# A conv-preact token-attention kernel: the importance of the picked pixels by matmul instead of by gather, and one scatter a slot over eight slots

### Which function is being tuned?

```python
# x: (32, 32, 110, 110) float32; _L0_conv_ref gets _gn(x) and its result is added to x
y = conv(x, conv_w, 7x7, dilation 5, one output channel)
imp = sigmoid(gelu(batchnorm(y)))                     # one number a pixel
xs = x * imp
_, idx = top_k(imp.reshape(B, -1), 192)               # 192 pixels an image
idx = sort(idx)
tokens = take(xs, idx) + make_pos(H * H, C)[idx]      # (B, 192, 32)
t2 = transformer_layer(tokens)                        # 8 heads, two norms, 64 wide feed-forward
xf = xs.at[idx].set(t2)                               # all other pixels keep x * imp
```

### What does the change do?

The importance of the picked pixels is no longer gathered from DRAM: one-hot rows times the three bf16 parts of the importance, on TensorE, give the importance rows of the picked pixels, and VectorE picks the column by a masked product and a sum. For that the splitting on GpSimd moves ahead of the picking (slots 62 to 64, from 83 to 85) and takes the unmasked importance; VectorE then masks the three parts instead of the one. Picking is done in two halves, in two slots. GpSimd issues two gathers a slot over eight slots (three before), and one scatter a slot over eight slots (two a slot over four before).

```diff
--- before.py
+++ after.py
@@ -79,7 +79,6 @@
         row_cols = take(H, 2)
         first_chunk = take(128, NB)
         tab_base = take(HALF, 8)
-        imp_base = take(HALF, 8)
         bones_f = take(128, 128)
         blk = sb("blk", [128, 128], fp16)
         bones = sb("bones", [128, 128], bf16)
@@ -135,11 +134,12 @@
         cs = sb("cs", [H, NB, 112], bf16)
         hot_a = eq_cg[:].rearrange("p a b j -> p (a b j)")[:, 0:NB * K].rearrange("p (b k) -> p b k", k=K)
         hot = sb("hot", [H, NB, K], bf16)
-        im = ce
+        left = sb("left", [H, NB, H])
         parts = sb("parts", [H, 3, NB, H], bf16)
         col = sb("col", [HALF, 8])
-        pixf = sb("pixf", [HALF, 3, 8])
-        idx = sb("idx", [HALF, 2, 3, 8], u32)
+        pixf = sb("pixf", [HALF, 2, 8])
+        idx = sb("idx", [HALF, 2, 2, 8], u32)
+        picked = left[0:HALF]
         tok_x = sb("tok_x", [HALF, 2, 8, C])
         tok_pos = sb("tok_pos", [HALF, 8, C])
         tok_imp = sb("tok_imp", [HALF, 8])
@@ -209,13 +209,13 @@
         tot_ok = raised("tot_ok")
         off_ok = raised("off_ok")
         hot_ok = raised("hot_ok")
-        pick_ok = raised("pick_ok")
-        pick_rd = raised("pick_rd")
-        im_ok = raised("im_ok")
+        split_ok = raised("split_ok")
+        pick_ok = raised("pick_ok", 2)
+        pick_rd = raised("pick_rd", 2)
         part_ok = raised("part_ok")
         parts_w = raised("parts_w", 1, 16)
         idx_ok = raised("idx_ok")
-        tok_in = raised("tok_in", 1, 24 * 16)
+        tok_in = raised("tok_in", 1, 16 * 16)
         diag_ok = raised("diag_ok")
         rep_ok = raised("rep_ok")
         tok_ok = raised("tok_ok")
@@ -272,8 +272,8 @@
         TAPS, SUM = (10, 17, 25, 31), (15, 20, 28, 32)
         GELU, IMP_OUT, FLAT, SEARCH, IMP_IN = 33, 35, 38, 40, 58
         MASKS, SCANS, RANKS, HOT, PICK, INDEX = 65, 66, 68, 70, 72, 72
-        GATHER, GATHERS = 74, (3, 3, 3, 3, 3, 3, 3, 3)
-        REST, SPLIT, PARTS_OUT = 74, (83, 84, 85), 87
+        GATHER, GATHERS = 74, (2, 2, 2, 2, 2, 2, 2, 2)
+        SPLIT, REST, PARTS_OUT = (62, 63, 64), 75, 87
         EMBED, PROJECT, SCORES = 82, 86, 87
         MIX, NORM, FEED, NORM2 = 114, 115, 118, 120
         SCATTER, BACK, IMPB = 122, 127, (123, 127, 135, 142)
@@ -431,7 +431,7 @@
             def imp_out(g):
                 sp.wait_ge(imp_ok, upto(imp_ok, g))
                 if g >= 2:
-                    sp.wait_ge(tok_in, upto(tok_in, g - 2))
+                    sp.wait_ge(flat_in, upto(flat_in, g - 2))
                     sp.wait_ge(imp_in, upto(imp_in, g - 2))
                 sp.dma_start(imp_rows[g % 2], ge[:]).then_inc(imp_w, 16)
 
@@ -444,7 +444,8 @@
 
             def imp_load(g):
                 if g:
-                    sp.wait_ge(im_ok, upto(im_ok, g - 1))
+                    sp.wait_ge(hot_ok, upto(hot_ok, g - 1))
+                    sp.wait_ge(split_ok, upto(split_ok, g - 1))
                 sp.dma_start(imp[:], imp_rows[g % 2]).then_inc(imp_in, 16)
 
             def parts_out(g):
@@ -588,16 +589,19 @@
                 mm(tr[0:H, OFFS:OFFS + 8], tri, tot[:], start=True, stop=True)
                 mm(tr[0:H, TOTS:TOTS + 8], ones[0:H, 0:H], tot[:], start=True, stop=True).then_inc(off_ok, 1)
 
-            def pick(g):
-                pe.wait_ge(hot_ok, upto(hot_ok, g))
+            def pick(g, half):
+                if half == 0:
+                    pe.wait_ge(hot_ok, upto(hot_ok, g))
+                    pe.wait_ge(split_ok, upto(split_ok, g))
                 for p in range(2):
                     for sem, value in sc_read[p][-1:]:
                         pe.wait_ge(sem, value)
-                    sc_read[p].append((pick_rd, upto(pick_rd, g)))
-                for half in range(2):
-                    for b in range(NB):
-                        last = mm(sc[0:HALF, half, 112 * b:112 * b + 112], hot[:, b, HALF * half:HALF * half + HALF],
-                                  cs[:, b, :], start=True, stop=True)
+                    sc_read[p].append((pick_rd, upto(pick_rd, g, half)))
+                for b in range(NB):
+                    rows = hot[:, b, HALF * half:HALF * half + HALF]
+                    mm(sc[0:HALF, 0, 112 * b:112 * b + 112], rows, cs[:, b, :], start=True, stop=True)
+                    for n in range(3):
+                        last = mm(sc[0:HALF, 1, H * b:H * b + H], rows, parts[:, n, b, :], start=n == 0, stop=n == 2)
                 last.then_inc(pick_ok, 1)
 
             def moments_spread(g):
@@ -765,8 +769,8 @@
                 for g, n in at(s, SCORES, U):
                     if n in value_at:
                         (values_turn if value_at[n][1] else values)(g, value_at[n][0])
-                for g, n in at(s, PICK):
-                    pick(g)
+                for g, n in at(s, PICK, 2):
+                    pick(g, n)
                 for g, n in at(s, FEED + 1):
                     feed_in(g)
                 for g, n in at(s, EMBED + 1):
@@ -985,27 +989,28 @@
             def split(g, n):
 
                 if n == 0:
-                    pool.wait_ge(im_ok, upto(im_ok, g))
+                    pool.wait_ge(imp_in, upto(imp_in, g))
                     if g:
                         pool.wait_ge(parts_w, upto(parts_w, g - 1))
+                        pool.wait_ge(idx_ok, upto(idx_ok, g - 1))
+                whole = left if n else imp
                 if n < 2:
-                    link(gp.tensor_copy(parts[:, n], im[:]))
-                    link(gp.tensor_tensor(im[:], im[:], parts[:, n], ALU.subtract))
+                    link(gp.tensor_copy(parts[:, n], whole[:]))
+                    link(gp.tensor_tensor(left[:], whole[:], parts[:, n], ALU.subtract))
                 else:
-                    gp.tensor_copy(parts[:, 2], im[:]).then_inc(part_ok, 1)
+                    gp.tensor_copy(parts[:, 2], left[:]).then_inc(split_ok, 1)
 
             def gather(g, n):
                 if n == 0:
                     pool.wait_ge(idx_ok, upto(idx_ok, g))
                     for i in range(4):
                         pool.wait_ge(tab_w[i], upto(tab_w[i], (U * g + U - 1 - i) // 4))
-                    pool.wait_ge(imp_w, upto(imp_w, g))
                     if g:
                         pool.wait_ge(tok_ok, upto(tok_ok, g - 1))
                     if g >= 2:
                         pool.wait_ge(t2_ok, upto(t2_ok, g - 2))
-                k, kind = n // 3, n % 3
-                dst, src = ((tok_x[:, g % 2, k, :], table[g]), (tok_imp[:, k:k + 1], imp_flat[g % 2]), (tok_pos[:, k, :], pos))[kind]
+                k, kind = n // 2, n % 2
+                dst, src = ((tok_x[:, g % 2, k, :], table[g]), (tok_pos[:, k, :], pos))[kind]
                 gp.indirect_dma_start(dst, None, src, bass.IndirectOffsetOnAxis(ap=idx[:, g % 2, kind, k:k + 1], axis=0)
                                       ).then_inc(tok_in, 16)
 
@@ -1055,12 +1060,13 @@
                 gp.tensor_tensor(lo, lo, rep[:, shift], ALU.add)
                 return gp.tensor_tensor(hi, hi, rep[:, shift], ALU.add)
 
-            def scatter(g, b, s):
-                pool.wait_ge(t2_ok, upto(t2_ok, g))
-                for k in (b, NB + b):
-                    (next_turn if k < NB else next_back)(s)
-                    gp.indirect_dma_start(table[g], bass.IndirectOffsetOnAxis(ap=idx[:, g % 2, 0, k:k + 1], axis=0),
-                                          rb[:, k, :], None).then_inc(scat[b], 16)
+            def scatter(g, n, s):
+                if n == 0:
+                    pool.wait_ge(t2_ok, upto(t2_ok, g))
+                b, k = n // 2, n // 2 + NB * (n % 2)
+                next_turn(s)
+                gp.indirect_dma_start(table[g], bass.IndirectOffsetOnAxis(ap=idx[:, g % 2, 0, k:k + 1], axis=0),
+                                      rb[:, k, :], None).then_inc(scat[b], 16)
 
             for w in (imp_b, y7, zrow, k_b):
                 gp.memset(w[:], 0.0)
@@ -1086,13 +1092,13 @@
                     norm_last(2, 3, ra).then_inc(t1_ok, 1)
                 for g, n in at(s, GATHER, len(GATHERS)):
                     for j, k in enumerate(range(sum(GATHERS[:n]), sum(GATHERS[:n + 1]))):
-                        (next_turn, next_back, next_count)[j](s)
+                        (next_turn, next_count)[j](s)
                         gather(g, k)
                 for g, n in at(s, NORM2 + 1):
                     pool.wait_ge(v2_ok, upto(v2_ok, g))
                     link(norm_last(5, 6, rb))
                     gp.tensor_tensor(rb[:], rb[:], tok_x[:, g % 2], ALU.add).then_inc(t2_ok, 1)
-                for g, n in at(s, SCATTER, 4):
+                for g, n in at(s, SCATTER, 2 * NB):
                     scatter(g, n, s)
                 for k in range(3):
                     for g, n in at(s, SPLIT[k]):
@@ -1165,8 +1171,6 @@
                 v.tensor_copy(tb[:], tr[0:H, THR:THR + NB]).then_inc(small_rd, 1)
                 dve.wait_ge(small_rd, upto(small_rd, g, TOPK_STEPS))
```

(43 more changed lines are left out.)

### What does the profiler show before the change?

The page is one execution under the profiler, slowest core; times in us unless marked ns, Lnnn a source line. Parts: engine busy times, 40 slices in busy tenths (PEclk is TensorE's granted clock), DMA queues, the critical chain, the costliest instruction groups (busy, mean ns, idle before and its releaser), DMA issues.

```text
span 1225.6 us, 21628 instructions
## 1 busy us (share of the span) xinstructions
PE 971.3 (79%) x6440; PEld 762.4 (62%) x6440; DVE 835.0 (68%) x2114; ACT 774.3 (63%) x1899; POOL 631.8 (52%) x851
## 2 busy tenths in 40 slices
PE   3986865689888988898889889986786786488676
PEld 2765643577667766776678667865664565366544
DVE  5345776488558967896879677976694676455644
ACT  2545644486547786877688768875866575267543
POOL 4333316632665368546854576557516655562352
PEclk8998988799879999999899999998987589699855
DMA  9998977555566989898989888965453555436778
GB/s 244 314 264 227 272 210 180 146 159 157 133 156 184 266 217 237 236 291 208 233 238 274 228 238 227 265 187 143 132 169 98 132 154 151 123 98 195 212 221 269
DMA packets 176252, 247.82 MB, mean 202 GB/s; under 512 B 65512, under 2 KB 71912, under 8 KB 176136
## 3 DMA queue, kind: packets, MB, share of 16 engines
q1 hardware_dynamic: 167944, 244.03, 71.9%
q0 software_dynamic: 8192, 2.40, 1.5%
HBM read 124.53 MB, written 121.80 MB: 201 GB/s over the span
## 4 chain that ended last, share of the span: by engine, by line
PE 38%; DVE 20%; ACT 12%; issue 9%; DMA 9%; another core or an unknown queue 6%; POOL 5%; SPq 1%; ACTq 0%; DVEq 0%; POOLq 0%
PE cv L527 10%; PE sc L646 7%; PE pp L659 4%; PE xb L511 4%; PE tr L561 3%; DVE res L1350 3%; ACT wgt L843 3%; PE ib L574 2%; ACT pr L872 2%; PE ms L675 2%; DMA table<-xt 2%; DMA X<-in_x 2%; DVE stats L1126 2%; DMA tok_pos<-in_pos,idx 2%
## 5 line engine op out<-in xcount | busy, mean ns | idle before, releaser
L527 PE MATMUL cv<-X,w_conv 128*128 128x330 f32 (+1 forms) x1024 | 302.2, 422 | 11.6 <-issue 5.9
L527 PEld LDWEIGHTS cv<-X,w_conv 128*128 128x128 f32 x1024 | 193.3, 203 | 45.9 <-issue 12.1
L843 ACT ACTIVATE wgt<-ib,eps_col,mom 128x440 f32<-128x440 f32 (+1 forms) x256 | 177.6, 701 | 46.3 <-DVE res L1350 22.0
L1145 DVE TENSOR_SCALAR_CACHE_REDUCE junk<-flat,th 128x379 bf16<-128x379 f32 x200 | 120.6, 603 | 115.3 <-ACT th L829 89.3
L511 PE MATMUL xb<-cst,X 128*110 128x128 f32 x900 | 153.7, 297 | 48.8 <-ACT xt L809 28.3
L646 PE MATMUL sc<-k_b,qm 128*128 128x192 f32 x768 | 172.2, 353 | 16.2 <-DVE pixf L1245 7.3
L1046 POOL TENSOR_SCALAR res<-res,mom 128x440 f32<-128x440 f32 (+1 forms) x152 | 96.0, 634 | 171.0 <-DVE res L1350 169.3
L1350 DVE SCALAR_TENSOR_TENSOR res<-tr,mom,wgt 128x440 f32<-128x440 f32 (+1 forms) x192 | 122.2, 641 | 71.4 <-PE tr L561 31.0
L809 ACT COPY xt<-xb 110x512 f32<-110x512 f32 x225 | 131.6, 585 | 58.9 <-PE xb L511 30.7
L872 ACT ACTIVATE pr<-sc,least 128x192 f32<-128x192 f32 x384 | 137.1, 415 | 31.0 <-DVE least L1314 18.6
L659 PE MATMUL pp<-cst,pr 128*96 128x128 f32 x768 | 122.5, 284 | 33.6 <-ACT pt L883 25.4
(11 more groups left out here) (170 smaller groups left out, 1534.2 us busy)
## 6 DMA issues: line engine op xcount, KB each, us to landing
table<-xt SPq DMA_DIRECT2D x240, 224.0 KB
rt<-table SPq DMA_DIRECT2D x240, 224.0 KB
out<-res SPq DMA_DIRECT2D x320, 137.5 KB
X<-in_x SPq DMA_DIRECT2D x64, 412.5 KB, 6.4
X<-in_x SPq DMA_DIRECT2D x64, 343.8 KB, 6.5
conv_rows<-cvr SPq DMA_DIRECT2D x64, 188.0 KB
y<-conv_rows SPq DMA_DIRECT2D x64, 165.4 KB
out<-res SPq DMA_DIRECT2D x64, 68.8 KB
```

What stands on the lines that cost most here:

```text
L527: last = mm(cv[:, 0:CUT[half]], w_conv[:, 4 * q + z], X[:, m % XI, at0:at0 + CUT[half]], start=z == 0, stop=z == 3)
L843: last = A(wgt[:, n % 2, at0:at0 + w], ib[:, at0:at0 + w], ACT.Identity, scale=mom[:, NB * g + b, 2:3], bias=eps_col[:, 1:2])
```

### How fast was the old version?

| what | value |
|---|---|
| time, median of 3 | 1160.03 us (1159.58 to 1165.3) |
| profiled execution, its span | 1225.6 us (another execution than the three timed ones) |
| busy: TensorE, its weight loads | 79%, 62% |
| busy: VectorE, ScalarE, GpSimd | 68%, 63%, 52% |
| mean granted TensorE clock | 0.884 |
| GpSimd waits for VectorE's `res` (L1350) | 169.3 us |
| chain of waits: longest part | TensorE, 38% of the span |

### What was predicted before the run?

No engine alone was taken to bound the kernel, but a chain of waits among TensorE, VectorE, ScalarE and GpSimd. 1160 - 20 - 5 + 14 + 4 = 1153 us, stated as 1152, 8 times in 10 between 1131 and 1174.

### Faster or slower?

Change in run time: -0.38%.

The kernel after takes 1155.93 us (median of 20 runs; before 1160.22 us, median of 20), ratio 0.9962 with a 95% interval of 0.9944 to 0.9981: 4.4 us less (0.0038 x 1160). The profiled execution of after took 1164.79 us with a span of 1163.0 us.

What follows compares the result with a forecast made beforehand.

Steps and rivals of the forecast that it cites:

- The likeliest case: Whole kernel: faster by over 0.5%, chance 0.53; within 0.5% had 0.17, slower by over 0.5% had 0.30.
- 25 us won and 18 us lost: Path time: 20 and 5 us saved on GpSimd's gathers, against 14 us added on VectorE and 4 us on TensorE.
- The prediction's own other case: Slack absorbs GpSimd's lag in gather slots, only additions count: 1178 us; slower by over 0.5% had chance 0.30.
- a quarter of GpSimd's 78 us: Gather slots: 64 importance gathers, 1.22 us each, make GpSimd fall behind; a quarter on the path, 20 us saved.
- 5 us for the last group: Last group of images: 5 us more saved by fewer gathers, as little else fills its slots.
- VectorE's additions: Picking slots: masked products, sums and further products, 5.1 us per group, 41 us in all, 14 us on the path.
- TensorE's 24 matmuls a group: Picking slots: added matmuls take 1.8 us a group, of which 4 us in all count.
- The scatter and the splitting: Scatter moves the same bytes, one per slot; importance splitting moves to earlier slots; 0 us counted for both.

### Why the prediction held, and where its sizes were off

**The main cause.** The change trades one cost for another of nearly the same size. Leaving out the 64 gathers of the importance, with nothing in their place, took the kernel before to 1117.7 us, ratio 0.9650 to runs of the kernel before on the same chip, 40.6 us less. What the change puts in their place gives 36.2 us back (ratio 0.9962 less 0.9650), and of that 32.5 us is VectorE's picking of the importance: with that picking left out, the kernel after took 1125.8 us, ratio 0.9682. 40.6 - 36.2 leaves the 4.4 us measured.

**The total.** Predicted were 1152 us, in 1131 to 1174; measured 1155.9 us. The likeliest case was a gain of over 0.5%, and it is 0.38% (0.19% to 0.56%). The forecast 8 us were the small remainder of two larger terms, 25 us won and 18 us lost. Both were too small, by 15.6 and 18.2 us, and that these errors cancel is luck. The prediction's own other case, 1178 us, lay outside its range.

**The gathers, put at a quarter of GpSimd's 78 us and 5 us for the last group, 25 us.** The mechanism was right, the size was not: 40.6 us, half of the 78. The quarter was put without a working, beside a trace in which GpSimd held 5% of the chain and whose span was 66 us above the timed runs. In the second profile of the same kernel GpSimd held 11% of the chain; without the gathers it held 3%, and after the change 3%. In the last group but one of before, the chain ran through GpSimd's issues without a break from 874.00 to 902.50 us. The gathers held up two things: VectorE's start on the tokens (waits of 26.9 us in all) and, as normalisation queues behind them on GpSimd, TensorE's convolution (25.4 us). Without the gathers these waits were 9.0 and 5.2 us. Some of the gain came by way of TensorE's clock, which the prediction doesn't mention: the granted clock in the middle of the kernel was 1.00 instead of 0.96, and the same matmuls kept TensorE busy for 12.2 us less. That part isn't separated.

**VectorE's additions, 41 us of work with 14 us on the path.** This is the term that was most off. The added rows measured 34.8 us; each masked product was put at 327 ns after the mean of a row whose records overlap, and took 260 ns of VectorE. But the part on the path was taken as a third, beside a share of VectorE of 20% in the chain, and nearly all of the picking counted: 32.5 us for 26.3 us of work. With the same work done, but on zeros in SBUF and after the PSUM tile had been given back to the scores, the kernel after took 1148.3 us, ratio 0.9872; so about 22 us of it is VectorE's time (15 to 29), and about 10 us the longer hold of the tile (5 to 15). The trace fits: TensorE's scores waited 14.0 us for the tile, where they had waited 7.3 us before, and its own second half of the picking 3.2 us. The masks, 8.5 us of the added work, hardly showed in the time, and VectorE's busy time as a whole rose by only 21.8 us, as other rows of it became shorter.

**Why the chain of before was a bad guide.** A share of the chain tells what held up the end with the gathers there. With the gathers kept in the kernel after it took 1179.4 us, ratio 1.0162, so the additions cost 18.8 us, not far from the 18 us forecast for VectorE and TensorE; with them gone, 36.2 us. So about half of the additions' cost was hidden as long as GpSimd lagged, and the change removes that lag. That the costs don't add is measured; which waits hide which was not followed through the trace. The chain fits it: where the gathers are left out of the kernel before, VectorE's share goes from 18% to 26%.

**TensorE's 24 matmuls a group, put at 4 us.** They were busy for 14.3 us and cost 1.9 us, give or take 7: the 4 us are neither borne out nor ruled out.

**The scatter and the splitting, put at 0.** With the scatter as before, the kernel after took 1156.1 us, ratio 0.9991 (0.9966 to 1.0016), against 0.9962: 3.4 us or nothing. The spreading may thus be most of the net 4.4 us, and that isn't settled. With VectorE's picking and the 24 matmuls both left out, the kernel after took 1124.0 us, ratio 0.9666, against 0.9650 for the kernel before without its gathers: all that is left of the change comes to 1.9 us, within the uncertainty of some 5 us. The splitting was not run alone.

### What carries over to other kernels?

When work is moved from one engine to another, ask what the receiving engine costs once the first one has been relieved: the share in the chain before the change is taken with the old bottleneck still there. Here the same additions cost 18.8 us beside the gathers and 36.2 us without them. Work that reads a PSUM tile for which other work waits costs its hold as well as its time: here the hold was about a third of what the picking cost. A total that comes out near says nothing of its terms: leave each one out by itself and measure it. And when a profiled span stands 66 us above the timed runs, profile again before sharing out the chain.

### What did the runs show of the hardware?

An indirect gather of 96 rows cost GpSimd 0.92 us plus 0.30 us to the next, 1.22 us, whether a row held one number or 32: `tok_imp`, with one number a row, had a mean of 935 ns, `tok_x` and `tok_pos`, with 32, had 949 and 920 ns in the first trace. So a gather of one number a row costs as much issue time as one of 128 bytes, and what saved time here was to have fewer of them.

VectorE's product of the tokens by the importance took 760 ns in the mean in the second profile of before, where GpSimd's splitting can run beside it, and 447 ns after, where it comes earlier. The cause isn't tested.

One profiled execution of the same program had a span of 1225.6 us, another 1156.0 us. In the long one 6% of the chain stood under another core or an unknown queue, a part that the second didn't show. What held it up isn't known.
